# Transformer layers of one core: 1024-column steps with four tiles in flight, and one summed product turned for the queries

## The chip, the cores and the metric

The kernel runs on one core of a Trainium2 chip. The metric is the device time of one execution in microseconds, as a median of several runs. PE is TensorE, DVE is VectorE, ACT is ScalarE, POOL is GpSimd and SP is the engine that issues the transfers.

## The reference

`x` has shape (1, 2048, 128), all in float32. A first attention (16 heads of 8, causal over 2048 tokens) is followed by a stack of six layers; both sit between layer norms and additions. The six layers are what the change is about:

```python
def attn_layer(x, Wqkv, qs, ksc, Wo):                 # x: (1, 2048, 128), 16 heads of 64
    q, k, v = split(x @ Wqkv)                         # 128 -> 3 * 1024
    q = l2norm(q) * qs;  k = l2norm(k) * ksc
    q = q * cos * scale + rotate_half(q) * sin * scale
    k = k * cos * inv + rotate_half(k) * sin * inv    # inv = 1 / scale
    out = local_attention(q, k, v)                    # windows of 32, each sees itself and the one before
    return out @ Wo                                   # 1024 -> 128

def ffn_layer(x, g, bln, W1, b1, W2, b2):
    xn = layernorm(x) * g + bln
    a, gate = split(xn @ W1 + b1)                     # 128 -> 2 * 341
    return a * gelu(gate) @ W2 + b2

for i in range(6):
    x = attn_layer(shift_tokens(x), ...) + x
    x = ffn_layer(shift_tokens(x), ...) + x
```

`shift_tokens` takes the upper 64 channels from the token before.

## The kernel before, in words

The first attention takes some 540 us and is not touched, nor is the stage after it (its output, two layer norms), except that its loads of the first layer's weights are grouped otherwise. The stage of the six layers is written engine by engine: each engine has one queue of instructions in an order written out by hand, and semaphores tie them together. `run_slots` walks over all layers. A layer is four chunks (512 tokens each) of four slots (one tile of 128 tokens each). Slot n (`count_of`) works on several tiles at once, in stages: "qk" of tile n, "turn" of tile n-1, "attend" of n-2 and "out" of n-3. "ffn" is the MLP of the chunk before: its normalisation in slot 2 of a chunk and all the rest in slot 3.

The work of a tile, with the lines of the profile:

- ACT copies the shifted tile to `xs` (L1217, L1218). PE projects it in 512-column banks `pj` (L1385): m = 0, 1 queries, 2, 3 keys, 4, 5 values.
- ACT takes each bank of queries and keys twice, squared (`squares`, L1224) and as it is (`raw`, L1227). DVE sums the squares per head (`ssum`, L1086) and clamps them (L1088). POOL raises them to the power -0.5 (`rnorm`, L1043).
- DVE multiplies `raw` by `rnorm` to `qk_n` (L1095) and this by the cosine table to `prod_c` (L1101) and by the sine table, halves swapped, to `prod_s` (L958). For m = 3 the sine product is POOL's. POOL also makes the table `tab` (L1037).
- PE turns both products with the identity (L1402), 128 columns at a time, and adds them in PSUM: `prod_c` with start, `prod_s` with stop, into `tb`. ACT copies them out to `qbd` (L1241) and `kt` (L1250), and makes the halo of the keys (L1258).
- PE makes scores in `sb` (mask L1413, 64 small matmuls L1421). DVE: maximum `smax` (L1110), subtraction `ssx` (L1113). ACT: exponential (L1263). DVE: sum (L1118), reciprocal (L1120), product `wprobs` (L1123).
- PE turns the probabilities into `ub` (L1434), ACT copies them to `ptbd` (L1270), PE multiplies with the values (L1451), which lie in `v_even` and, moved by 32 rows by a transfer of the SP queue, in `v_odd`. ACT copies to `ot` (L1277), PE projects it out (L1460), DVE adds the stream to `Z` (L1129).
- The MLP of four tiles: shift (L1283, L1284), turn (L1469), statistics (L1135, L1140), rows (L1148), turn back (L1475), `xn` (L1290), three pairs of features (L1488) with GELU (L1296) and product `hid` (L1156), output (L1495), addition to `Y` (L1163).

In a plain slot PE's order is: scores of n-2, projection of n's queries, output projection of n-3, then turn m = 0, 1, values' projection, turn m = 2, 3 (all of n-1), turn of the probabilities of n-2, keys' projection of n, values of n-2. The scores and the turn of their probabilities so are in one slot. DVE's order is: softmax in, first half of softmax out, rotation of keys of n-1 around the Z addition of n-3, second half of softmax out, then sums and rotation of n.

Of the kernel before, what the change touches and what calls it, by code (L numbers as in the profile page):

```python
# [45 lines left out]
def sandwich_kernel(nc, x_in, w_attn, w_proj, wqkv, q_scale, k_scale, wo, ln_g, ln_b, w1, b1, w2, b2,  # L46
# [35 lines left out]
    with outer:  # L82
# [97 lines left out]
        with ExitStack() as ctx:  # L180
# [492 lines left out]
        wqk_loaded, wv_loaded, wo_loaded, ffn_loaded = (  # L673
            sem(x) for x in ("wqk_loaded", "wv_loaded", "wo_loaded", "ffn_loaded"))


        with o_stack, ExitStack() as ctx:
# [16 lines left out]
            with nc.Block() as block:  # L694
                @block.sync
                def _(sp):
                    for m in range(QKC + 2):
                        cols = slice(m * BANK, (m + 1) * BANK)
                        sp.dma_start(wqkv_sb[:, cols], wqkv[0, :, cols]).then_inc(wqk_loaded if m < QKC else wv_loaded, 16)
# [111 lines left out]
        with ExitStack() as ctx:  # L811
            sb, ps, sem2 = alloc(ctx)
            SIN_ON_GPSIMD = (3,)
            FFN_LOADS = 4 + 3 * NF

# [9 lines left out]
            xs = [sb(f"xs{s}", [P, P]) for s in range(2)]  # L825
            tab = [sb(f"tab{s}", [P, 4, DIM_HEAD]) for s in range(2)]
            squares = [sb(f"squares{m}", [P, HC, DIM_HEAD]) for m in range(QKC)]
            ssum = [sb(f"ssum{m}", [P, HC]) for m in range(QKC)]
            rnorm = [sb(f"rnorm{m}", [P, HC]) for m in range(QKC)]
            raw = [sb(f"raw{m}", [P, HC, DIM_HEAD]) for m in range(QKC)]  # L830
            qk_n = [sb(f"qk_n{m}", [P, HC, DIM_HEAD]) for m in range(QKC)]
            prod_c = [sb(f"prod_c{m}", [P, HC, DIM_HEAD]) for m in range(QKC)]
            prod_s = [sb(f"prod_s{m}", [P, HC, DIM_HEAD]) for m in range(QKC)]
            v_odd = [sb(f"v_odd{s}", [P, INNER]) for s in range(2)]
            G = PC * 2
            smax = [sb(f"smax{b}", [P, G]) for b in range(2)]
            ssx = [sb(f"ssx{b}", [P, G, 2 * WINDOW]) for b in range(2)]
            den = [sb(f"wden{b}", [P, G]) for b in range(2)]
            rden = [sb(f"wrden{b}", [P, G]) for b in range(2)]
            probs = [sb(f"wprobs{b}", [P, G, 2 * WINDOW]) for b in range(2)]  # L840
# [10 lines left out]
            pj = [ps(f"pj{b}", [P, BANK]) for b in range(2)]  # L851
            tb = [ps(f"tb{b}", [P, BANK]) for b in range(2)]
            sb_ = [ps(f"sb{b}", [P, BANK]) for b in range(2)]
            ub = [ps(f"ub{b}", [P, BANK]) for b in range(2)]


            def per(name, count):
# [22 lines left out]

            COUNT0 = 2
            ahead = {
                "gpsimd": (tabled, *rsqrted, *[sin_done[m] for m in SIN_ON_GPSIMD], f_rstd),
# [783 lines left out]
```

## Time and profile before

| | us |
|---|---|
| median of 3 runs | 2567.16 (2566.37 to 2567.49) |
| the profiled execution, its own time | 2563.93 |
| its span | 2562.1 |
| PE busy | 2347.4 |
| DVE busy | 2089.0 |
| ACT busy | 1810.9 |
| POOL busy | 1016.2 |

Busy time is that of instructions on an engine; a matmul is pipelined, so its duration is longer than the distance to the next one. PE and PEld are TensorE's matmuls and weight loads. "Granted clock" is the share of full speed that TensorE was given (1.00 is 2.4 GHz, 0.50 is 1.2 GHz).

### The profile page before, as it was taken

The numbers are of one execution on the slowest core, as the hardware profiler recorded it, in microseconds if no ns is written. First come the engines' busy times: TensorE is split into PE (matmuls) and PEld (weight loads), VectorE is DVE, ScalarE is ACT, GpSimd is POOL, SyncE is SP. The second block draws the span as 40 slices with busy tenths as digits, with TensorE's granted clock in tenths as the row PEclk, the third lists the DMA queues.
The fourth block names the chain that finished last, engine by engine and source line by source line (L and its number), as shares of the span: only waits on it lengthen the run. The fifth ranks groups of instructions, "written<-read, shape, count | busy, mean of one in ns | idle before, by whom it ended". The sixth has DMA issues, their size and how long they took to land. (4 is left out here: it accounts for less than half of the span.)

```text
span 2562.1 us, 62273 instructions
## 1 busy us (share of the span) xinstructions
PE 2347.4 (92%) x22932; PEld 1491.6 (58%) x22932; DVE 2089.0 (82%) x4208; ACT 1810.9 (71%) x3179; POOL 1016.2 (40%) x699
## 2 busy tenths in 40 slices
PE   5899999968999999999999999999999999999995
PEld 3333332235766666666666666666666666676663
DVE  6688999148988889888898888888888888898883
ACT  2355566847877777877778777777777777777771
POOL 1000000025554545545545545554545454554440
PEclk7789999989999999999999999999999999999996
DMA  5200000021100111001111011101111001110110
GB/s 129 53 15 11 11 11 1 1 81 34 34 25 25 50 35 43 25 25 50 35 35 33 25 50 35 35 26 31 44 41 35 25 26 44 47 35 25 28 30 17
DMA packets 57379, 86.92 MB, mean 34 GB/s; under 512 B 16553, under 2 KB 37863, under 8 KB 57191
## 3 DMA queue, kind: packets, MB, share of 16 engines
q1 hardware_dynamic: 57191, 84.46, 11.9%
q8 instruction: 113, 1.85, 0.3%
q14 instruction: 75, 0.61, 0.1%
HBM read 29.51 MB, written 4.19 MB: 13 GB/s over the span
## 5 line engine op out<-in xcount | busy, mean ns | idle before, releaser
L1043 POOL TENSOR_TENSOR rnorm<-ssum,minus_half 128x8 f32<-128x8 f32 x384 | 665.4, 1742 | 418.0 <-DVE ssum L1088 417.9
L1385 PE MATMUL pj<-wqkv_sb,xs 128*128 128x512 f32 x1152 | 563.1, 608 | 35.0 <-ACT raw L1227 27.1
L524 ACT ACTIVATE probs<-st 128x1024 f32<-128x1024 f32 (+3 forms) x320 | 272.2, 894 | 204.8 <-PE st L612 103.1
L453 DVE TENSOR_REDUCE mpart<-sc 128x1 f32<-128x512 f32 (+3 forms) x640 | 347.8, 604 | 76.0 <-PE sc L589 49.1
L1402 PE MATMUL tb<-ident,prod_c 128*128 128x128 f32 x1536 | 351.2, 274 | 51.6 <-issue 46.9
L958 POOL TENSOR_TENSOR prod_s<-qk_n,tab 128x512 f32<-128x512 f32 x96 | 168.8, 1758 | 533.8 <-DVE qk_n L1095 533.8
L1402 PE MATMUL tb<-ident,prod_s 128*128 128x128 f32 x1536 | 349.3, 273 | 0.0
L1385 PEld LDWEIGHTS pj<-wqkv_sb,xs 128*128 128x128 f32 x1152 | 194.7, 191 | 195.0 <-issue 145.9
L1095 DVE TENSOR_TENSOR qk_n<-raw,rnorm 128x512 f32<-128x512 f32 x384 | 263.8, 687 | 50.5 <-POOL rnorm L1043 50.2
L1086 DVE TENSOR_REDUCE ssum<-squares 128x8 f32<-128x512 f32 x384 | 260.2, 678 | 50.4 <-ACT squares L1224 50.4
L1263 ACT ACTIVATE ssx<-ssx 128x512 f32<-128x512 f32 x192 | 120.9, 630 | 227.8 <-DVE ssx L1113 227.8
L1101 DVE TENSOR_TENSOR prod_c<-qk_n,tab 128x512 f32<-128x512 f32 x384 | 265.8, 692 | 13.2
L1402 PEld LDWEIGHTS tb<-ident,prod_c 128*128 128x128 f32 x1536 | 216.5, 141 | 97.8 <-issue 93.1
L1241 ACT ACTIVATE qbd<-tb 64x512 f32<-64x512 f32 x384 | 227.3, 592 | 33.5 <-PE tb L1402 26.3
L1224 ACT ACTIVATE squares<-pj 128x512 f32<-128x512 f32 x384 | 229.2, 597 | 22.4 <-PE pj L1385 20.5
L1227 ACT ACTIVATE raw<-pj 128x512 f32<-128x512 f32 x384 | 231.3, 602 | 5.7 <-issue 5.7
L1421 PEld LDWEIGHTS sb<-kt,qbd 128*64 128x64 f32 x6144 | 204.2, 137 | 53.2 <-issue 53.1
L1402 PEld LDWEIGHTS tb<-ident,prod_s 128*128 128x128 f32 x1536 | 216.3, 141 | 31.5 <-issue 31.3
L1421 PE MATMUL sb<-kt,qbd 128*64 128x64 f32 x6144 | 231.1, 226 | 0.8 <-issue 0.8
L1270 ACT ACTIVATE ptbd<-ub 64x512 f32<-64x512 f32 x384 | 226.2, 589 | 6.9 <-PE ub L1434 2.2
L586 PE MATMUL sc<-k_rows,q_rows 72*128 72x512 bf16 (+3 forms) x640 | 207.7, 377 | 12.2 <-DVE mpart L453 4.8
L1460 PEld LDWEIGHTS ub<-ot,wo_sb 128*128 128x128 f32 x1536 | 186.3, 192 | 45.5 <-issue 45.4
(134 smaller groups left out, 4127.7 us busy)
## 6 DMA issues: line engine op xcount, KB each, us to landing
v_odd<-v_even SPq DMA_DIRECT2D x96, 384.0 KB, 3.5
v_odd<-v_even SPq DMA_DIRECT2D x96, 128.0 KB, 3.4
wqkv_sb<-in_L_ffn_Wqkv_dram SPq DMA_DIRECT2D x36, 256.0 KB, 3.5
q_rows<-q_parts SPq DMA_DIRECT2D x48, 96.0 KB
k_rows<-k_parts SPq DMA_DIRECT2D x12, 384.0 KB
wo_sb<-in_L_ffn_Wo_dram SPq DMA_DIRECT2D x6, 512.0 KB, 4.2
rot<-const_rot_dram SPq DMA_DIRECT2D x1, 2048.0 KB, 9.6
w_sb<-in_L_ffn_W_dram SPq DMA_DIRECT2D x6, 341.0 KB
```

The costliest lines, as they stand in the source:

```text
L453: v.tensor_reduce(mpart[b % 2][:, 4 * hh + ii, kc:kc + 1], sc_bank[unit_slot[k] % SC][:, 0:width(ii, kc, chunk_of(b))], AX.X, ALU.max).the ...
L524: a.activation(probs[n % 2][:, 2 * r:2 * r + 2, off:BANK], st_bank[r][:, :, off:BANK], ACT.Exp, scale=float(DK) ** -0.5).then_inc(exp_done ...
L1043: g.tensor_tensor(rnorm[m][:], ssum[m][:], minus_half[:, 0:HC], ALU.pow).then_inc(rsqrted[m], 1)
L1086: v.tensor_reduce(ssum[m][:], squares[m][:], AX.X, ALU.add).then_inc(summed[m], 1)
L1095: v.tensor_tensor(qk_n[m][:], raw[m][:], rnorm[m][:].unsqueeze(2).broadcast_to([P, HC, DIM_HEAD]), ALU.mult).then_inc(normed[m], 1)
L1101: v.tensor_tensor(prod_c[m][:], qk_n[m][:], tab[s][:, k, :].unsqueeze(1).broadcast_to([P, HC, DIM_HEAD]), ALU.mult).then_inc(cos_done[m], 1)
L1224: a.activation(squares[m][:], pj[m % 2][:].rearrange("p (h d) -> p h d", h=HC), ACT.Square).then_inc(squared[m], 1)
L1227: a.activation(raw[m][:], pj[m % 2][:].rearrange("p (h d) -> p h d", h=HC), ACT.Copy).then_inc(copied[m], 1)
L1241: last = a.activation(qbd[rows, m * PC:(m + 1) * PC, :, h, :], tb[m % 2][rows, :].rearrange("p (a w q) -> p a w q", a=PC, w=NW), ACT.Copy)
L1385: pe.matmul(pj[m % 2][:], xs[s][:], wqkv_sb[:, m * BANK:(m + 1) * BANK], start=True, stop=True).then_inc(proj_full[m], 1)
L1402: last = pe.matmul(tb[m % 2][:, a * P:(a + 1) * P], src[m][:].rearrange("p h d -> p (h d)")[:, a * P:(a + 1) * P], ident[:], start=(k == 0 ...
L1421: last = pe.matmul(sb_[b][64 * g:64 * g + 64, col:col + 2 * WINDOW], qbd[:, pair, win, :, :].rearrange("p h q -> p (h q)"), kt[s][:, pair, ...
```

## The change

1. All steps of 512 columns in the layers become steps of 1024: `pj`, `tb`, `sb` and `ub` are one tensor of two banks each instead of two of one bank. Queries are p = 0, keys p = 1, values p = 2. One instruction of DVE, ACT or POOL does what two did; `ssum` and `rnorm` hold queries and keys together (32 columns), so that a tile has one clamp and one power instead of four of each.
2. `raw` has two buffers (the second one in `yrow`, which is free at that time), `xs` has four.
3. Both sine products are POOL's. For the queries DVE then adds `prod_s` to `prod_c`, and PE turns the sum alone: 8 matmuls instead of 16. Keys are turned as before.
4. The stages move: qk of tile n, rotation of n-1, turn, scores and softmax, and the projection of values of n-2, and turn of probabilities, values and output of n-3. The probabilities that slot n turns were made in the slot before.
5. The MLP lags one chunk more and is spread over the four slots. It uses the banks of the scores, no longer `pj` and `tb`. Slot 0: statistics, rows, turn back. Slot 1: feature pairs 0 and 1. Slot 2: pair 2 and output. Slot 3: addition to Y, shift and turn of the next chunk. A run has one chunk more for it at the end.
6. Weights are loaded in three pieces of 512 KB instead of six of 256 KB.

The core of the diff:

```diff
-            COUNT0 = 2
+            COUNT0 = 6
-                    def power(n, m):
-                        g.wait_ge(clamped[m], done(n))
-                        g.wait_ge(normed[m], done(n - 1))
-                        g.tensor_tensor(rnorm[m][:], ssum[m][:], minus_half[:, 0:HC], ALU.pow).then_inc(rsqrted[m], 1)
+                    def power(n):
+                        g.wait_ge(clamped, done(n))
+                        for p in range(2):
+                            g.wait_ge(normed[p], done(n - 1))
+                        g.tensor_tensor(rnorm[:].rearrange("p k h -> p (k h)"), ssum[:].rearrange("p k h -> p (k h)"),
+                                        minus_half[:, 0:2 * HEADS], ALU.pow).then_inc(rsqrted, 1)
...
+                    def add_products(n):
+                        v.wait_ge(cos_done[0], done(n))
+                        v.wait_ge(sin_done[0], done(n))
+                        v.tensor_tensor(prod_c[0][:], prod_c[0][:], prod_s[0][:], ALU.add).then_inc(added, 1)
...
+                    def turn_probs(n):
+                        pe.wait_ge(prob_made, done(n))
+                        pe.wait_ge(pv_taken, done(n - 1))
+                        pe.wait_ge(z_made, done(n - 1))
```

The order of each engine in a slot, as the new `chunk` functions have it (k is the slot of the chunk):

```
POOL  [k=0: ffn_power]  sines(n-1, queries)  sines(n-1, keys)  make_table(n)  power(n)
DVE   [k=0: ffn_stats] [k=3: add_ffn]  rotate(n-1, 0)  [k=0: ffn_rows] [k=1: hidden 0] [k=2: hidden 2]
      rotate(n-1, 1)  add_products(n-1)  [k=1: hidden 1]  sums(n, 0)  sums(n, 1)  clamp(n)
      soft_in(n-2)  soft_out(n-2)  add_stream(n-3)
ACT   shift_tile(n)  halo(n-2)  [k=1: ffn_scale]  take_q(n-2)  [k=1: gelu 0] [k=2: gelu 2]
      take_pt(n-3)  take_qk(n, 0)  take_k(n-2)  [k=1: gelu 1]  [k=3: ffn_shift]
      take_o(n-3)  take_qk(n, 1)  exps(n-2)  take_v(n-2)
PE    turn_qk(n-2, 0)  [k=1: feature 0] [k=2: feature 2]  turn_probs(n-3)  project(n, 0)
      turn_qk(n-2, 1)  [k=1: feature 1]  values(n-3)  project(n, 1)  scores(n-2)
      project_out(n-3)  project(n-2, 2)  [k=0: ffn_turn_back] [k=2: ffn_out] [k=3: ffn_turn]
SP    shift_values(n-2); at a layer's start weights p = 0, 1 before it in slot 0, p = 2 after it in slot 1
```

## Rows read from the trace of the kernel before

**Rows 1.** The page's busy time: us, share of the span, instructions.

```profile
PE 2347.4 (92%) x22932; PEld 1491.6 (58%) x22932; DVE 2089.0 (82%) x4208; ACT 1810.9 (71%) x3179; POOL 1016.2 (40%) x699
```

**Rows 2.** Order of time on DVE, the Z additions: start us, duration us.

```profile
626.06 0.28 DVE L1129 TENSOR_TENSOR Z<-ub,Y 128x128 f32<-128x128 f32 x1
...
698.86 0.28 DVE L1129 TENSOR_TENSOR Z<-ub,Y 128x128 f32 x1
...
1423.48 0.28 DVE L1129 TENSOR_TENSOR Z<-ub,Y 128x128 f32 x1
...
1503.23 0.29 DVE L1129 TENSOR_TENSOR Z<-ub,Y 128x128 f32 x1
...
1528.29 0.29 DVE L1129 TENSOR_TENSOR Z<-ub,Y 128x128 f32<-128x128 f32 x1
...
1545.81 0.28 DVE L1129 TENSOR_TENSOR Z<-ub,Y 128x128 f32<-128x128 f32 x1
...
2467.01 0.28 DVE L1129 TENSOR_TENSOR Z<-ub,Y 128x128 f32 x1
```

**Rows 3.** Order of time on DVE in a plain slot.

```profile
1534.18 0.69 DVE L1095 TENSOR_TENSOR qk_n<-raw,rnorm 128x512 f32<-128x512 f32 x1 [1.01 <-POOL rnorm L1043]
...
1535.52 0.68 DVE L958 TENSOR_TENSOR prod_s<-qk_n,tab 128x512 f32<-128x512 f32 x1
```

**Rows 4.** Order of time on PE in a plain slot: starts of blocks.

```profile
1526.96 0.27 PE L1402 MATMUL tb<-ident,prod_c 128*128 128x128 f32 x1
...
1528.71 1.88 PE L1385 MATMUL pj<-wqkv_sb,xs 128*128 128x512 f32 x4
...
1532.17 1.04 PE L1434 MATMUL ub<-ident,wprobs 128*128 128x128 f32 x8
1533.05 1.88 PE L1385 MATMUL pj<-wqkv_sb,xs 128*128 128x512 f32 x4
1534.86 0.34 PE L1451 MATMUL ub<-ptbd,v_odd 128*64 128x64 f32 x4
...
1536.88 0.39 PE L1413 MATMUL sb<-wmask,ident_bf 128*128 128x512 bf16 x1
...
1539.78 1.98 PE L1385 MATMUL pj<-wqkv_sb,xs 128*128 128x512 f32 x4
```

**Rows 5.** ACT: groups by shape (busy us, mean ns), and a switch of tables.

```profile
L524 ACT ACTIVATE probs<-st 128x1024 f32<-128x1024 f32 x224 | 218.5, 1022 | 138.2 <-PE st L607 100.5 <-PE st L612 36.7
...
1506.16 1.28 ACT L1296 ACT_TABLE_LOAD   x1
1507.46 0.69 ACT L1296 ACTIVATE gate<-pj,b_col 114x512 f32<-114x512 f32 x1
```

**Rows 6.** POOL: groups by line, busy us and mean ns.

```profile
L1043 POOL TENSOR_TENSOR rnorm<-ssum,minus_half 128x8 f32<-128x8 f32 x384 | 665.4, 1742 | 418.0 <-DVE ssum L1088 417.9
...
L958 POOL TENSOR_TENSOR prod_s<-qk_n,tab 128x512 f32<-128x512 f32 x96 | 168.8, 1758 | 533.8 <-DVE qk_n L1095 533.8
...
L1037 POOL TENSOR_TENSOR tab<-rot,qk_scales 128x256 f32 (+1 forms) x96 | 112.3, 1170 | 6.4 <-DVEq L899 6.4
...
L1053 POOL TENSOR_TENSOR frstd<-frstd,minus_half 128x4 f32<-128x4 f32 x24 | 25.8, 1074 | 26.9 <-DVE frstd L1143 26.8
```

**Rows 7.** TensorE's clock: stretches (column PEclk) in the first slots, and PE's idle.

```profile
606.00:608.00 2.00, 1.63 (x3) 0.50 (x2) 1.93 (x4) 1.99 (x5) 0.00 (x0) 0.77 0.02 4
608.00:610.00 2.00, 2.00 (x7) 1.11 (x6) 1.97 (x4) 1.94 (x5) 0.51 (x1) 0.50 0.00 0
610.00:612.00 2.00, 1.44 (x11) 1.22 (x10) 1.93 (x5) 1.13 (x3) 2.00 (x2) 0.87 0.13 41
...
605.70 1.13 PE L1385 MATMUL pj<-wqkv_sb,xs 128*128 128x512 f32 x2 [1.62 <-ACT raw L1227]
607.19 2.07 PE L1385 MATMUL pj<-wqkv_sb,xs 128*128 128x512 f32 x2 [0.37 <-ACT raw L1227]
```

**Rows 8.** Transfers of the values' shift: KB each, median us from issue to landing.

```profile
v_odd<-v_even SPq DMA_DIRECT2D x96, 384.0 KB, 3.5
```

More of the change, by code:

```diff
@@ new lines, in chunk @@
+                            if mlp and k == 1:
+                                hidden(f, 0)
+                            if mlp and k == 2:
+                                hidden(f, 2)
+                            if "rotate" in stages:
+                                rotate(n - 1, 1, 1 - s)
+                                add_products(n - 1)
+                            if mlp and k == 1:
+                                hidden(f, 1)
+                            if "qk" in stages:
+                                sums(n, 0)
+                                sums(n, 1)
+                                clamp(n)
@@ new lines, in scores @@
+                    def scores(n, first, s):
+                        pe.wait_ge(sc_taken, done(n - 1))
+                        which = 0 if first else 1
+                        for r in range(2):
+                            pe.matmul(sb_[:, r * BANK:(r + 1) * BANK], ident_bf[:],
+                                      wmask[:, which:which + 1, :].broadcast_to([P, BANK // P, P]),
+                                      start=True, stop=False, skip_group_check=True)
+                        for p in range(2):
+                            pe.wait_ge(turn_taken[p], done(n))
+                        pe.wait_ge(halo_made, done(n))
+                        for pair in range(PAIRS):
@@ L1499, in chunk @@
                     def chunk(l, c, slots):
-                        f, _ = ffn_chunk(l, c)
+                        f = ffn_count(l, c)
                         for k, stages in enumerate(slots):
                             n, s = count_of(l, c, k), k % 2
-                            qk, turn, attend = (x in stages for x in ALL[:3])
-                            norm, mlp = ("ffn" in stages and k == x for x in (2, 3))
-                            after = f - 1 if k == 0 else None
+                            qk, attend, out = (x in stages for x in ("qk", "attend", "out"))
+                            mlp, norm = MLP in stages, NORM in stages and k == 3
@@ L1516, in chunk @@
-                                project(n, 1, s)
-                            if "out" in stages:
+                                    pe.wait_ge(w_loaded[0], (l + 1) * 16)
+                                project(n, 0, k)
+                            if attend:
+                                turn_qk(n - 2, 1)
+                            if mlp and k == 1:
+                                feature(f, 1)
+                            if out:
+                                values(n - 3, s ^ 1)
```

703 lines of the change are left out of this document (307 added, 396 removed).

## The prediction

> **What bounds the kernel now.** I read the page's busy shares first: PE is busy 92% of the span and DVE 82% [rows 1], so neither can be called the bound from shares alone. Next the starts of the Z addition, which comes once per tile of 128 tokens and so marks the pace [rows 2]. From 698.86 to 2467.01 us run 22 chunks of four tiles, 80.4 us each; one chunk without a layer boundary takes 79.75 us (1423.48 to 1503.23), so five boundaries cost 1768.15 - 22 x 79.77 = 13 us together. Inside a chunk a slot without MLP takes 17.52 us (1528.29 to 1545.81) and the slot that holds the whole MLP takes 25.06 us (1503.23 to 1528.29).
>
> The order of time on DVE then shows a plain slot with one hole: 1.01 us for rnorm from POOL [rows 3]. So 16.5 us of DVE work plus this wait set 17.52, while PE's own work is a little less. From the starts on PE [rows 4] I take PE's blocks for one tile: 16 turn matmuls 1.75 (1526.96 to 1528.71), a pair of projections 1.72, or 1.81 when small matmuls follow, turning the probabilities 0.88, values 2.02, scores 2.90. The output projection has 16 matmuls of the turn's size: about 1.78. One tile: 32 turn matmuls 3.5, three pairs 5.2, and 0.9 + 2.0 + 2.9 + 1.8, 16.3 us.
>
> **The change, priced.** A DVE operation costs 0.285 us at 128 columns and 0.685 at 512 [rows 2, 3], so 1.04 ns a column: 1.22 us at 1024, and the next one, if it needs nothing of this one, starts about 0.08 us before its end. Merging pairs saves about 0.15 us each. DVE also loses the three sine products (3 x 0.61 in pitch) and gets one add of 1024 columns (1.14). In sum DVE's work in a plain slot falls from 16.5 to about 13.8: 2 x (1.25 + 1.14) rotate, 1.14 add, 2.4 + 0.2 sums and clamp, 2.45 maximum and subtraction, 1.24 + 0.24 + 1.15 + 0.2 for sum, reciprocal, product and Z. PE loses 8 turn matmuls a tile, 0.87 us. ACT takes about 1.02 us for 1024 columns [rows 5]; with twelve such steps, two short ones and the halo it works some 13 us a slot, with room.
>
> POOL gets both sine products at 1024 columns and one power of 32 columns. Sine: 1.17 at 256 and 1.76 at 512 columns [rows 6] give 2.94 by that slope, 3.5 by doubling; I take 3.2, since the two forms differ. Power: 1.07 at 4 columns and 1.74 at 8 give 5.75 at 32; four of today's would be 6.97, a flat price 1.74. I take 5.75. With the table 1.17, POOL works 13.3 us a slot.
>
> None of these sums is the new pace, because the order makes a ring. TensorE's queue is in order; in a slot it now runs: turn queries, turn probabilities of tile n-3, project queries, turn keys, values, project keys, scores of n-2, output projection, project values. The probabilities that it turns early in one slot come from the scores made late in the slot before. Around the ring, with 0 where PE starts to turn probabilities:
> PE 0.88 + 1.72 + 1.75 + 2.02 + 1.81 + 2.90, and 0.08 to the modelled end: 11.16. DVE maximum and subtraction 0.04 + 1.255 + 1.225: 13.68. ACT's exponential 0.04 + 1.06: 14.78. DVE sum, reciprocal, product 0.03 + 1.24 + 0.24 + 1.15, then Z, for which this turn waits too, 0.285: 17.75. Semaphore and weight load about 0.3: **18.05 us a slot**, more than today's 17.52. Output projection and projection of values lie under the softmax (11.1 to 14.7), as do the queries' turn (to 15.6) and the MLP work put there. Today the softmax had 1.81 + 1.78 + 1.75 + 1.72 + 1.75 = 8.8 us of other PE work between scores and turn, so there was no such ring.
>
> What else must fit in 18.05: keys' squares are copied after the project of keys (8.3 to 9.3), their sum and clamp on DVE end at 10.8, power on POOL ends at 16.9, before rotation begins at 17.8. The margin is 0.9, plus 1.3 that DVE has before it would wait for the squares anyway; only a power above about 7.9 us would bind. DVE is at the scores 0.35 us before they end, so its savings buy nothing more. The shifted values (SP queue) are issued after the copy of values at 15.8 and needed 6.7 us later, at 4.4 of the next slot; they land in 3.5 [rows 8]. Four xs buffers only let values be projected two slots late.
>
> The MLP is now spread. Slot 0: statistics and rows add 2.6 us to DVE (end of clamp 11.0): hidden, 18.05. Slot 1: ACT must finish shift, halo and xn before the first feature pair (17.8), so turning the probabilities starts 1.5 late, and the second feature pair stands on the ring, 1.72: 21.3. Slot 2: the third pair is under the softmax, but table load and GELU come ahead of ACT's copy of probabilities [rows 5], values 0.7 late: 18.75. Slot 3: the MLP's output matmuls just fill the hole: 18.1. Sum 76.2, and 0.1 for a table load at the loop's head: **76.3 us a chunk against 79.77, minus 3.5**. So the gain is not the removed work as such. Today's chunk is four plain slots plus 7.5 for the MLP slot (25.06 - 17.52) and 2.15 for the slot with the statistics (79.77 - 25.06 - 3 x 17.52); these 9.7 become 4.1, and the ring costs 4 x 0.53 on top.
>
> The rest: the first slots have power and rotation in series without cover. Per tile 14.5, 14.5 and then 1024-wide steps before the first Z: 643 instead of 626.06 [rows 2], plus 17. The second chunk takes 4 x 18.05 instead of 72.8, minus 0.6. Boundaries the same 13: on the SP queue the first 512 KB wait behind the values' shift of slot 3, as four pieces of 256 KB do now. Of the tail (2562.1 - 2467.0 = 95.1) the last MLP and the stage after it keep their chain; the chunk ahead thins out in both, four slots in the new with one to three stages (15 + 17 + 11 + 5), about what it takes now: minus 1.5, an estimate. Sum: 17 - 0.6 - 22 x 3.5 - 1.5 = -62: span 2500, own time 2502.
>
> **TensorE's clock.** The hole ahead of turning probabilities is about 1.9 us in slots 3 to 0 and 0 to 1, longer than any of a steady chunk today. At 604 to 607 two holes of 1.62 and 0.37 us were followed by 1.2 GHz: granted shares 0.77, 0.50 and 0.87 over three stretches of 2 us [rows 7] lose 1.7 us of PE's work. Holes of 0.8 us a slot cost nothing. The new ones lie close under the one that fell: I take one fall in three chunks, 22 / 3 x 1.7 = 12. At none it is 0; at one for each of 44 holes, 75.
> Forecast for the profiled execution 2514; the runs' median stands 3 us above it now, which I leave inside the range.
>
> A rule that would cost time: the Trainium skill, ScalarE: Activation LUTs, What ACT_TABLE_LOAD costs, puts a switch of table set at 1283 ns plus 1380 ns of drain. The change goes from two switches a chunk to four. The row shows the load in 1.28 us and GELU starting 0.02 us after its end [rows 5]: no drain. By the page slot 2 would get 1.4 us more, some 30 us in all (2544); by the row nothing more than I counted.
>
> **Rivals.**
> (a) The ring binds and the clock mostly holds: 2480 to 2545, around 2514. Chance 0.62.
> (b) PE alone is the bound (softmax hidden, no ring): 4 x 15.4 + 8.7 = 70.3 a chunk, minus 208, and 15 more at the start: 2371. (8.7 is three feature pairs of 1.72, an output of six passes at 0.43, and two turns of 0.44.) Only if the order let PE go past the wait; chance 0.04. A milder case, a ring 0.4 us shorter and no falls: 2465 to 2480, chance 0.14.
> (c) Slower. The clock falls after the holes of every chunk: two falls and a late exponential. It decides from 62 / (22 x 1.7) = 1.7 falls a chunk; at two and a half, 2502 + 22 x 4.2 = 2595. Speaks for it: [rows 7]. Against: each hole is shorter than the 1.99 us there, and PE is busy for 14 us after it. Chance 0.08.
> (d) POOL becomes the ring: power costs 6.97 and sines 3.5, both stretched by DVE's reads. Alone still inside the margin; above 7.9, each further us costs 4 a chunk, 88 in all; at 8.5: 2555. It decides for slower from 7.9 + 62 / 88 = 8.6. Chance 0.08.
> (e) Costs of (c) or (d) that meet the gain within 5 us: 0.04.
>
> **Numbers.** The measure can tell about 0.2%, 5 us. Faster: (a), (b) and half of (d), 0.86; same 0.04; slower 0.10. Range 2465 to 2555: from the shorter ring to (d)'s 8.5 us.
>
> **What would show it.** Right: Z starts 18.0, 21.3, 18.8, 18.1 us apart; PE's only steady idle stands before the turn of probabilities and ends with Z; DVE waits for nothing of POOL; rnorm at 5.8, prod_s at 3.2 us. Wrong: DVE idle on rnorm (POOL), PE shares at 0.5 in steady chunks (clock), values waiting for ptbd in all slots (ACT), or a Z pace of 17 or less (no ring).

## Result: slower by 3.8%, because VectorE is held by GpSimd's sine products

| | before | changed |
|---|---|---|
| median, us | 2566.76 (4 runs, 2563.03 to 2567.49) | 2662.45 (4 runs, 2659.41 to 2663.32) |
| ratio to before | | 1.0379, 95% interval 1.0361 to 1.0397 |
| profiled execution, us | 2563.93 | 2663.32 |
| its span, us | 2562.1 | 2661.5 |
| mean granted clock | 0.970 | 0.939 |

The forecast was 2514, in a range of 2465 to 2555: the time went the other way. The page of the changed kernel has these rows for [rows 1, 6] (busy us, share of the span, instructions; then groups with busy us and mean ns):

```profile
PE 2304.2 (87%) x22164; PEld 1430.6 (54%) x22164; DVE 2155.4 (81%) x2672; ACT 1735.2 (65%) x2070; POOL 1404.6 (53%) x507
...
L961 POOL TENSOR_TENSOR prod_s<-qk_n,tab 128x1024 f32<-128x1024 f32 x192 | 646.0, 3365 | 342.4 <-DVE qk_n L1101 257.5
L1045 POOL TENSOR_TENSOR rnorm<-ssum,minus_half 128x32 f32<-128x32 f32 x96 | 520.9, 5426 | 229.2 <-DVE ssum L1094 229.2
...
L1114 DVE TENSOR_TENSOR prod_c<-prod_c,prod_s 128x1024 f32<-128x1024 f32 x96 | 325.0, 3385 | 0.0
...
L1106 DVE TENSOR_TENSOR prod_c<-qk_n,tab 128x1024 f32<-128x1024 f32 x192 | 235.2, 1225 | 50.5 <-issue 37.4
```

DVE should have had less to do than before (2089.0) and has more. Two groups of the same shape, both with two inputs in SBUF, stand side by side: the cosine product takes 1225 ns, and the addition 3385 ns, with no idle ahead of it. It is not waiting for `prod_s` in the sense of a semaphore; the instruction itself is long.

The Z additions, which mark the pace as in [rows 2] (start us, duration us; the 1st, 5th and 93rd of 96):

```profile
658.08 0.28 DVE L1137 TENSOR_TENSOR Z<-ub,Y 128x128 f32<-128x128 f32 x1
...
737.01 0.28 DVE L1137 TENSOR_TENSOR Z<-ub,Y 128x128 f32<-128x128 f32 x1
...
2573.59 0.28 DVE L1137 TENSOR_TENSOR Z<-ub,Y 128x128 f32 x1
```

| | before | changed | difference | forecast |
|---|---|---|---|---|
| to the 5th Z | 698.86 | 737.01 | +38.2 | +16.4 |
| 22 chunks | 1768.15 | 1836.58 | +68.4 | -77, and 12 for the clock |
| tail | 95.1 | 87.9 | -7.2 | -1.5 |
| span | 2562.1 | 2661.5 | +99.4 | -62, and 12 for the clock |

So the chunks hold the miss: 83.5 us each, where 76.3 and the boundaries' 0.6 were forecast. One chunk without a disturbance has slots of 19.95, 20.80, 20.80 and 19.28 us (k = 3, 0, 1, 2), 80.8 in sum. Of the 6.6 us of miss in an average chunk, 80.8 - 76.3 = 4.5 belong to the pace itself, and some 2 to disturbances: the first slot of a layer takes 23.2 to 24.5 us, and in four layers the first slot of the third chunk, where the outer loop jumps back, takes 24.9 to 25.6.

The slot k = 2 of one chunk of the changed kernel, from its second cosine product on, order of time on DVE (start us, duration us, idle before and what ended it):

```profile
1458.04 1.23 DVE L1106 TENSOR_TENSOR prod_c<-qk_n,tab 128x1024 f32<-128x1024 f32 x1
1459.18 3.39 DVE L1114 TENSOR_TENSOR prod_c<-prod_c,prod_s 128x1024 f32<-128x1024 f32 x1
1462.49 2.33 DVE L1088 TENSOR_REDUCE ssum<-squares 128x16 f32<-128x1024 f32 x2
1464.93 0.18 DVE L1094 TENSOR_SCALAR ssum<-ssum 128x32 f32<-128x32 f32 x1
1465.02 1.22 DVE L1119 TENSOR_REDUCE smax<-sb 128x16 f32<-128x1024 f32 x1
1466.27 1.22 DVE L1122 TENSOR_TENSOR ssx<-sb,smax 128x1024 f32<-128x1024 f32 x1
1468.62 1.22 DVE L1127 TENSOR_REDUCE wden<-ssx 128x16 f32<-128x1024 f32 x1 [1.12 <-ACT ssx L1261]
1469.87 0.25 DVE L1129 RECIPROCAL wrden<-wden 128x16 f32<-128x16 f32 x1
1470.16 1.22 DVE L1132 TENSOR_TENSOR wprobs<-ssx,wrden 128x1024 f32<-128x1024 f32 x1
1471.30 0.28 DVE L1137 TENSOR_TENSOR Z<-ub,Y 128x128 f32 x1
```

In these rows DVE's only gap above 0.11 us is the 1.12 us for the exponential. Its sum over the whole slot (1452.02 to 1471.30, 19.28 us) is the 13.8 us of the forecast, plus 2.17 for the addition (its pitch is 3.31, not 1.14), 0.51 for a normalization of 1.73 us, 0.67 for the `hid` product of slot 2, and idle of 0.91 (for GELU, ahead of `hid`) and 1.12: 19.18. Here DVE's queue, not the ring through PE, sets the pace. Slot 1 is another case: its 20.80 us are the same in e1 below, where the addition is not held.

What holds the addition is seen from POOL's rows beside DVE's. Slot 0 of the same kernel, POOL:

```profile
1494.76 3.32 POOL L961 TENSOR_TENSOR prod_s<-qk_n,tab 128x1024 f32<-128x1024 f32 x1 [0.49 <-DVE qk_n L1101]
1499.23 3.40 POOL L961 TENSOR_TENSOR prod_s<-qk_n,tab 128x1024 f32<-128x1024 f32 x1 [1.16 <-DVE qk_n L1101]
```

and DVE:

```profile
1494.63 1.23 DVE L1106 TENSOR_TENSOR prod_c<-qk_n,tab 128x1024 f32<-128x1024 f32 x1
1495.77 1.36 DVE L1156 TENSOR_SCALAR xr<-sb,mv,frstd 128x128 f32<-128x128 f32 x4
1497.05 2.11 DVE L1101 TENSOR_TENSOR qk_n<-yrow,rnorm 128x1024 f32<-128x1024 f32 x1
1499.19 1.23 DVE L1106 TENSOR_TENSOR prod_c<-qk_n,tab 128x1024 f32<-128x1024 f32 x1
1500.33 3.38 DVE L1114 TENSOR_TENSOR prod_c<-prod_c,prod_s 128x1024 f32<-128x1024 f32 x1
```

POOL's first sine product ends at 1498.08 and the normalization at 1499.16; the second ends at 1502.63 and the addition at 1503.71: each 1.08 us after POOL, although the one began 1.03 us and the other 2.30 us before POOL's end. A DVE operation with two inputs in SBUF and 1024 columns that starts while POOL's product runs is as long as what is left of that product, plus 1.08 us: so it is for all 96 additions and for all 91 normalizations that start so (1.08 to 1.09). The cosine product at 1499.19 started 0.04 us before POOL's instruction: it keeps its 1.23 us, and POOL's takes 3.40, where the shortest of the 192 takes 2.64. Of these two, whichever comes second waits. The Trainium skill, SBUF — State Buffer, section "SBUF: two separate sides", has this as a lock: GpSimd and a VectorE operation with two SBUF inputs claim one pair of ports, the first holds it for its whole instruction and the other blocks. These rows agree with it.

### The profile page after: what moved, and what is told of

Its sections match the earlier page's. It is cut to its first block and busy times, and to the rows that moved or that the text cites. A ratio compares the mean times of both kernels' runs of the same rounds, so it can differ in the third digit from the quotient of the medians.

```text
span 2661.5 us, 55885 instructions
## 1 busy us (share of the span) xinstructions
PE 2304.2 (87%) x22164; PEld 1430.6 (54%) x22164; DVE 2155.4 (81%) x2672; ACT 1735.2 (65%) x2070; POOL 1404.6 (53%) x507
## 5 line engine op out<-in xcount | busy, mean ns | idle before, releaser
L961 POOL TENSOR_TENSOR prod_s<-qk_n,tab 128x1024 f32<-128x1024 f32 x192 | 646.0, 3365 | 342.4 <-DVE qk_n L1101 257.5
L1045 POOL TENSOR_TENSOR rnorm<-ssum,minus_half 128x32 f32<-128x32 f32 x96 | 520.9, 5426 | 229.2 <-DVE ssum L1094 229.2
L1114 DVE TENSOR_TENSOR prod_c<-prod_c,prod_s 128x1024 f32<-128x1024 f32 x96 | 325.0, 3385 | 0.0
L1363 PE MATMUL tb<-ident,prod_c 128*128 128x128 f32 x1536 | 284.4, 281 | 29.6 <-issue 16.4
L1106 DVE TENSOR_TENSOR prod_c<-qk_n,tab 128x1024 f32<-128x1024 f32 x192 | 235.2, 1225 | 50.5 <-issue 37.4
L1226 ACT ACTIVATE squares<-pj 128x1024 f32<-128x1024 f32 x192 | 196.6, 1024 | 102.0 <-PE pj L1347 100.1
L1088 DVE TENSOR_REDUCE ssum<-squares 128x16 f32<-128x1024 f32 x192 | 226.0, 1206 | 15.6 <-ACT squares L1226 15.6
L1241 ACT ACTIVATE qbd<-tb 64x1024 f32<-64x1024 f32 x192 | 194.4, 1012 | 34.9 <-PE tb L1363 33.8
L1268 ACT ACTIVATE ptbd<-ub 64x1024 f32<-64x1024 f32 x192 | 195.1, 1016 | 31.5 <-PE ub L1395 29.7
L607 PE MATMUL st<-q_rows,k_rows 75*128 75x512 bf16 (+3 forms) x640 | 190.3, 365 | 19.0 <-DMA q_rows<-nm 16.6
L1410 PE MATMUL ub<-ptbd,v_odd 128*64 128x64 f32 x3072 | 190.2, 226 | 17.8 <-ACT ptbd L1268 17.8
```

The lines of the kernel that those rows point to most:

```text
L961: eng.tensor_tensor(dst[:, :, ::-1, :], src, table.broadcast_to([P, HEADS, 2, DIM_HEAD // 2]), ALU.mult).then_inc(sin_done[p], 1)
L1045: g.tensor_tensor(rnorm[:].rearrange("p k h -> p (k h)"), ssum[:].rearrange("p k h -> p (k h)"), minus_half[:, 0:2 * HEADS], ALU.pow).then ...
L1088: v.tensor_reduce(ssum[:, p, :], squares[p][:], AX.X, ALU.add).then_inc(summed[p], 1)
L1106: v.tensor_tensor(prod_c[p][:], qk_n[p][:], tab[s][:, 2 * p, :].unsqueeze(1).broadcast_to([P, HEADS, DIM_HEAD]), ALU.mult).then_inc(cos_do ...
L1114: v.tensor_tensor(prod_c[0][:], prod_c[0][:], prod_s[0][:], ALU.add).then_inc(added, 1)
L1226: a.activation(squares[p][:], src, ACT.Square).then_inc(squared[p], 1)
```

## Experiments

Two theories were open after this reading. **Held**: DVE's addition costs what POOL's sine product has left, and moved clear of it the ring of the forecast appears. **Other costs**: the addition is slow by itself (it writes over its input), the clock falls into the new holes, or the ring was priced wrong. Slots are given as k = 3, 0, 1, 2, from Z to Z in undisturbed chunks. Ratios are to the kernel before, run on the same chip.

### e1_add_late: the addition behind the softmax's subtraction

```diff
                                 rotate(n - 1, 1, 1 - s)
-                                add_products(n - 1)
...
                                 soft_in(n - 2)
+                                add_products(n - 1)
                                 soft_out(n - 2)
```

> The add of the queries' products on DVE comes after the softmax's subtraction instead of right after the rotation, so POOL runs its power of 32 columns beside it and no longer a sine product. Theory A (DVE and POOL hold each other up when both stream long operands from SBUF): the add falls from 3.38 to about 1.25 us, it lies under the exponential (1.13 us of wait today), DVE's slot falls by 3.3 us and the ring through TensorE takes over: slots of 18.1 to 21.3 us, a chunk of about 77.5, 2545 us. Theory B (the add of two full 1024-column operands costs 3.38 by itself, in place or from its addresses): it stays 3.38, stands in the ring, slots of 20.3 or more, 2650 to 2700 us.

Measured: 2565.95 us (2563.15 to 2573.8), ratio 1.0005 (0.9993 to 1.0017), span 2561.3. The move alone takes away all of the loss. Slots 18.71, 18.25, 20.80, 18.50: 76.26 us a chunk, where the forecast of the ring was 76.3. Order of time on DVE of this kernel:

```profile
1491.69 1.23 DVE L1119 TENSOR_REDUCE smax<-sb 128x16 f32<-128x1024 f32 x1
1492.94 1.23 DVE L1122 TENSOR_TENSOR ssx<-sb,smax 128x1024 f32<-128x1024 f32 x1
1494.09 1.22 DVE L1114 TENSOR_TENSOR prod_c<-prod_c,prod_s 128x1024 f32<-128x1024 f32 x1
1495.29 1.22 DVE L1127 TENSOR_REDUCE wden<-ssx 128x16 f32<-128x1024 f32 x1
1496.55 0.25 DVE L1129 RECIPROCAL wrden<-wden 128x16 f32<-128x16 f32 x1
1496.83 1.22 DVE L1132 TENSOR_TENSOR wprobs<-ssx,wrden 128x1024 f32<-128x1024 f32 x1
```

and on POOL:

```profile
1491.83 5.43 POOL L1045 TENSOR_TENSOR rnorm<-ssum,minus_half 128x32 f32<-128x32 f32 x1 [2.20 <-DVE ssum L1094]
```

The addition takes 1.22 us and fills the gap in which DVE waited 1.12 us for the exponential, so it costs DVE's queue next to nothing: the sum behind it starts 0.03 us after the exponential's end. It starts inside POOL's power (94 of the 96 do) and isn't held by it, nor is `wprobs`, also with two inputs in SBUF. By the rule of the Trainium skill as told above such a GpSimd operation would hold them too; here the sine product does and the power does not, and the measurement decides. The other way round the power is held: the one that starts behind an addition, at 605.66 us, takes 6.34 us instead of 5.43.

The keys' normalizations are still held in e1 (2.21 us on average, those of the queries 1.22). That seems to cost nothing there: DVE then waits some 2 us for the keys' squares anyway, and e13 below, where these are shorter, can't be told from e8.

But 22 chunks take 2476.16 - 721.43 = 1754.7 us, 79.8 each, not 76.3: 77 us lie in disturbed chunks, where 25 (13 and 12) were forecast. That is a second miss.

### e2_no_add: no addition, PE turns both products as before

```diff
-                                add_products(n - 1)
...
-                        parts = (prod_c,) if p == 0 else (prod_c, prod_s)
+                        parts = (prod_c, prod_s)
```

> The add is taken out and TensorE turns both products of the queries again (16 matmuls instead of 8), all else as changed. If the add is what made the kernel slow: DVE's slot falls by 3.3 us, the 0.87 us more on TensorE lie in the hole ahead of the turn of probabilities, ring of 18.1 us in a plain slot, a chunk of 76.5 to 78, 2520 to 2550 us. If the ring or the clock made it slow and the add only filled a wait: within 20 us of the changed kernel's 2662.

Measured: 2559.78 us (2545.46 to 2567.04), ratio 0.9986 (0.9969 to 1.0002). Slots 19.57, 18.26, 20.80, 18.50: 77.1. PE's eight further matmuls a tile (0.87 us in the forecast) show in slot 3 alone, by 19.57 - 18.71 = 0.86; in the others they lie in the hole ahead of the turn of the probabilities. The addition, where it is not held, is worth 0.9 us a chunk, and no measurable part of the whole.

### e3_add_waits: the addition waits for the keys' sine product

```diff
                         v.wait_ge(sin_done[0], done(n))
+                        v.wait_ge(sin_done[1], done(n))
```

> DVE's add waits until POOL has made the keys' sine product too, so that only POOL's table can run beside it. Theory A: the add's own time is 1.25 to 1.8 us, after a wait of about 1 to 2.3 us; the kernel's time stays near 2662. Theory B: the add stays 3.38 and the kernel gets slower by about 1.5 us a slot, 2780.

Measured, one profiled run: 2737.53 us, where the theory of the hold had put some 2662. The addition's mean falls to 1632 ns, and idle of 225.8 us before it, for POOL's `prod_s`, appears. The mean stays above 1.22 us since POOL's table product (0.74 us at 1508.86) begins ahead of it: the addition from 1509.04 takes 1.64 us and ends, once more, 1.08 us after POOL's instruction. The time of the hold has turned into a wait, and the whole is slower still: (156.6 + 225.8) us for the 96 additions against 325.0.

### e4_out_of_place: the sum goes to another buffer

```diff
-                        v.tensor_tensor(prod_c[0][:], prod_c[0][:], prod_s[0][:], ALU.add)...
+                        v.tensor_tensor(qk_n[0][:], prod_c[0][:], prod_s[0][:], ALU.add)...
```

> The add writes to the buffer of qk_n instead of over its own first operand; TensorE turns that buffer. Same place beside the keys' sine product. Theory A: 3.38 us as before. Theory B in the form 'in place is slow': 1.25 us and a kernel near 2550.

Measured, one profiled run: 2713.03 us, addition 3383 ns. That the addition writes over its input is not the cause. The run is slower than the changed kernel since `qk_n` is now free only after the turn (idle of DVE's normalizations for PE: 50.9 + 109.4 us).

### e7_before_with_add: the addition alone, in the kernel before

For m = 0 and 1 DVE adds the two products of 512 columns, and PE turns the sum. DVE makes both products there, so that POOL isn't in it.

```diff
+                        if m < 2:
+                            v.wait_ge(cos_done[m], done(n))
+                            v.wait_ge(sin_done[m], done(n))
+                            v.tensor_tensor(prod_c[m][:], prod_c[m][:], prod_s[m][:], ALU.add).then_inc(added[m], 1)
```

> The kernel before, with this one part of the change alone: DVE adds the queries' two products (512 columns each, beside POOL's power, not beside a sine product) and TensorE turns the sum. The add should take 0.69 us as other 512-column operations; DVE's chain sets the plain slot, so each slot gets 2 x 0.68 longer: 17.5 to about 18.9, 125 us slower (2690). If TensorE were the bound of the kernel before: up to 80 us faster.

Measured: 2720.22 us (2718.61 to 2722.33), ratio 1.06 (1.0571 to 1.0628). The addition takes 693 ns, the plain price of 512 columns, and the plain slot goes from 17.52 to 19.11 us: DVE's work sets the pace there, and the additions with the idle ahead of them (133.0 and 20.4 us in all, for 96 tiles) cost it 1.6. With the addition in a place where DVE is the bound, even its plain price makes a slower kernel.

### e12_sine_quarters: the changed kernel with each sine product in four instructions

The addition keeps its first place; POOL's product of 1024 columns is given as four of 256. This tells a hold for the length of an instruction from two engines that share a bandwidth.

```diff
-                eng.tensor_tensor(dst[:, :, ::-1, :], src, table...)
+                for q in range(4):
+                    hs = slice(q * HEADS // 4, (q + 1) * HEADS // 4)
+                    last = eng.tensor_tensor(dst[:, hs, ::-1, :], src[:, hs, :, :], table...)
```

> The changed kernel, with each of GpSimd's sine products given as four instructions of 256 columns instead of one of 1024; nothing else differs, VectorE's addition keeps its place. Theory H (an operation of VectorE with two inputs in SBUF is held until the GpSimd instruction that runs at that moment is over, and then takes its own time): the addition falls from 3.38 us to between 1.1 and 2.0 us, the queries' and keys' normalization to between 1.1 and 2.0; the plain slot falls from 19.95 us to between 18.3 and 19.0, and the kernel to 2560 to 2600 us (as with the addition moved behind the softmax, 2566), if four starts cost GpSimd no more than 0.3 us in sum. Theory S (the two engines share a bandwidth while both read, whatever the instructions' sizes): the addition stays at 3.2 to 3.5 us, and the time at 2650 to 2680 us. A third outcome: GpSimd's quarters are now held behind VectorE's operations in turn, and the sine product as a whole grows beyond 4.5 us.

Measured: 2587.12 us (2585.48 to 2599.5), ratio 1.0098 (1.0069 to 1.0126), so 75 us less than the changed kernel, from a split that adds instructions and takes no work away. Its tiles (duration in ns: shortest, median, longest):

```profile
L963 POOL TENSOR_TENSOR prod_s<-qk_n,tab x768: 714/735/1772, 594.1 to 2505.3; 128x256 f32<-128x256 f32 x192
...
L1109 DVE TENSOR_TENSOR prod_c<-qk_n,tab x192: 1224/1226/1660, 594.0 to 2500.1; 128x1024 f32<-128x1024 f32 x192
L1117 DVE TENSOR_TENSOR prod_c<-prod_c,prod_s x96: 1658/1746/1755, 600.0 to 2502.5; 128x1024 f32<-128x1024 f32 x96
```

The addition's median is 1746 ns instead of 3384: it waits for the rest of one quarter only. By the theory of a shared bandwidth it would have stayed. The hold is for one instruction. It works both ways: a quarter takes 714 ns when nothing is in its way, 1772 at most, and 1191 on average, so the four together take 4.76 us (3.37 as one): POOL's product now waits behind DVE up to four times. Slots 3 and 2 are back at 18.71 and 18.50, slot 0 takes 19.5 to 19.8.

### e10_no_keys_sine: without the sine product of the keys

The changed kernel, addition in its first place. It leaves out the keys' sine product on POOL, and PE turns the cosine product of the keys alone (8 matmuls less), so its result is not the layer's.

```diff
-                                sines(n - 1, 1, 1 - s)
...
-                        parts = (prod_c,) if p == 0 else (prod_c, prod_s)
+                        parts = (prod_c,)
```

> The changed kernel with its add in place, but without the keys' sine product (left out of the computation; TensorE turns only the cosine product of the keys, 8 matmuls less), so that POOL makes only the table while DVE adds. If it is POOL's sine product that holds up the add: 1.22 us (up to 1.7 beside the table) in the same place, slots about 2 us shorter, 2540 to 2570 us. If the place on DVE matters (behind the keys' cosine product): 3.38.

Measured, one profiled run: 2564.41 us. In the same place of DVE's queue, the addition takes 1213 ns: what ran beside it on POOL is gone. POOL's table product now starts earlier, and 72 of the cosine products that start during it are held in their turn (1.64 us). Slots 18.7, 19.06 to 19.4, 19.9 to 21.6, 18.5.

### e5_turn_late and e9_ring_short: a shorter ring

If the ring PE, DVE, ACT, DVE, PE sets the slot, then to turn the probabilities after the queries' and keys' work should shorten it. In e5 (e1, with the turn of the probabilities behind the keys' turn, the values behind the keys' projection, and `take_pt` behind `take_k`):

```diff
-                                turn_probs(n - 3)
...
                                 turn_qk(n - 2, 1, s)
+                                turn_probs(n - 3)
...
-                                values(n - 3, s ^ 1)
...
                                 project(n, 1, k)
+                                values(n - 3, s ^ 1)
```

> On top of the late add: TensorE turns the probabilities of n-3 after the projection of queries and the turn of keys, and projects the keys between that turn and the values; ACT copies in the same order. The ring gets shorter by those 3.5 us (0.88 + 1.8 + 0.4 wait + 2.0 + 2.9, and 6.9 of softmax: 15.0). Theory of the ring: plain slots fall from 18.2 to 18.7 us to about 15.5, where TensorE's own work is the bound, a chunk from 76.3 to about 68 to 72, and the hole ahead of the turn is gone and with it the fall of the clock: 2400 to 2470 us. Rival: DVE with POOL is the bound (power 5.4, sines 3.4 each): slots stay above 17.5 us, over 2530.

Measured: 2654.28 us (2646.19 to 2663.49), ratio 1.0332 (1.03 to 1.0364), slots 19.25, 18.39, 22.17, 19.89. ACT's copy of the values' output stands ahead of the keys' squares in its queue; PE now makes that output behind the keys' projection, so the squares come late and DVE waits for them 277.1 us between 700 and 2450 us (5.3 at most). e9 puts ACT's queue in an order that fits, on the base of e8 below:

```diff
-                                take_pt(n - 3)
...
                                 take_k(n - 2, s)
...
+                                take_pt(n - 3)
+                                take_qk(n, 1, s)
...
                                 take_o(n - 3)
-                                take_qk(n, 1, s)
                                 exps(n - 2)
```

> The late add, the inner loop written out, and the later turn of probabilities again, this time with ACT copying the keys' projection (squares and raw) before it copies the values' output. In the first try ACT waited for the values' output first, so that DVE's sums waited for the keys' squares (277 us between 700 and 2450). Theory of the ring: plain slots at 15.5 to 16.5 us instead of 18.25, a chunk of 68 to 72, 2400 to 2440 us. Rival (DVE with POOL the bound): slots of 17.5 or more, no faster than 2529.

Measured: 2577.04 us (2575.54 to 2582.05), ratio 1.005 (1.0035 to 1.0066); e8 itself is at 0.9855. Slots 19.25, 17.90, 21.65, 19.42. DVE's waits in e9, between 700 and 2450 us (us in total, times, longest):

```profile
DVE smax L1119 <- PE sb L1386: 159.5, 70, 2.4
DVE ssum L1088 <- ACT squares L1228: 72.0, 48, 2.1
```

The waits moved to the scores. The 15.5 to 16.5 us that were expected of a plain slot did not come: another chain of about the same length stands behind the ring. That it runs through ACT's queue (exponential, copy of values, shift, queries' copy, keys' turn, turn of probabilities) is a reading of the order, not shown by a run of its own.

### e6_busy_hole: PE kept busy ahead of the turn of the probabilities

```diff
+                        for _ in range(6):
+                            pe.matmul(ub[:, BANK:2 * BANK], ident_bf[:], wmask[:, 1:2, :]..., start=True, stop=True)
                         pe.wait_ge(prob_made, done(n))
```

> On top of the late add: six extra matmuls of the mask (bf16, 512 columns, about 1.9 us) into the free half of ub ahead of each turn of probabilities, so that TensorE isn't idle there. If the granted clock (0.97 between 700 and 2450 us with the late add) falls through this hole: clock back to 0.99 or 1.00 and 20 to 40 us faster than the late add (2566 to about 2535). If the clock costs nothing because it falls where nothing waits: same time, or a few us slower where the extra matmuls are late.

Measured: 2603.4 us (2597.02 to 2605.98), ratio 1.0148 (1.012 to 1.0176). The clock between 700 and 2450 us is 0.98 instead of e1's 0.97, the clock falls 15 times in the 22 chunks instead of 20, and the added matmuls are in the way in slots 1 (22.10) and 3 (19.21), where there is no hole. On balance they cost 37 us.

### e8_unrolled and e11_before_unrolled: no jump inside a layer

e1 with the loop over chunks 2 and 3 written out for every engine, and the kernel before with its loop over chunks 1 to 3 written out:

```diff
-                    with loop(eng, 2, NCH) as c:
+                    for c in range(2, NCH):
```

> On top of the late add: the inner loop over chunks 2 and 3 is written out, so that a layer has one jump back instead of three jumps. With the loop, DVE, PE and ACT start late by 2 to 4 us where a chunk's code is entered anew (idle with no releaser). If the jumps cost it: two thirds of some 12 us a layer go, 2566 to about 2530. If instructions run late because they are new (any code not just executed), the chunk that now repeats gets late as well: no gain or up to 20 us slower.

> The kernel before with its inner loop over chunks 1 to 3 written out, nothing else. Its steady chunks are as long as on code just run (79.77), so what can be gained is only the 2.6 us a layer at the jumps: 0 to 13 us faster. If code runs late on every first pass: up to 20 us slower. It tells how much of the 37 us that the same edit gave the changed kernel belongs to its new schedule.

Measured: e8 takes 2528.88 us (2523.15 to 2534.67), ratio 0.9855 (0.9823 to 0.9888), the first version that beats the kernel before. e11 takes 2557.49 us (2551.42 to 2559.19), ratio 0.9962 (0.9947 to 0.9977). Writing the loop out is worth 37 us in the new order and 9 in the old. At the jumps of e1 several engines stand still without waiting for anything the profile shows. Waits that the profile puts down so (us in total, times, longest), whole span, in e1:

```profile
DVE prod_c L1106 <- issue: 28.2, 12, 3.4
DVE stats L1143 <- issue: 16.5, 4, 4.3
PE tb L1365 <- issue: 14.8, 4, 4.0
DVE smax L1119 <- issue: 13.1, 5, 2.8
```

and in e8:

```profile
DVE prod_c L1106 <- issue: 19.3, 7, 5.0
...
PE tb L1365 <- issue: 3.6, 1, 3.6
DVE stats L1143 <- issue: 3.3, 1, 3.3
```

The largest row, `prod_c`, is no standstill. At each of these waits POOL's sine product of the keys, which waits for PE's turn of the keys as `prod_c` does, is released by PE and starts 0.08 us after `prod_c`: DVE waited for that turn, e8's 5.0 us at a layer's start among them. The other rows stay without a cause in the trace, nine waits of DVE and four of PE in e1. They stand where the outer loop jumps back (four times) and, on `smax`, in the last slot of a layer's first chunk. One place is left in e8, behind the end of the loop.

e8's 22 chunks take 1717.95 us, 78.1 each against 76.2 undisturbed, 41 us in all. A wait of PE for the layer's weights is left at the start of each of five layers, 17.0 us in all, 4.5 at most; the slots there hold 27 of the 41 us. The end of the loop holds 5, and falls of the clock alone 9 (see the clock below).

### e13_unrolled_quarters: e8 with the sine products in quarters

> The version with the addition behind the softmax and the inner loop written out (2528.9 us), with each of GpSimd's sine products given as four instructions of 256 columns. Theory H: the addition stands clear of the sine product already, so only the keys' normalization (1.62 to 1.81 us each) gets shorter, to 1.2 to 1.6; it lies outside the ring of the slot, so the time moves by less than 0.5%: 2518 to 2535 us. Theory S: the normalization doesn't change; 2526 to 2532 us. If four instructions cost GpSimd over 1 us more than one, the addition waits for the product, and the time rises above 2540 us in either theory.

Measured: 2525.03 us (2513.91 to 2529.45), ratio 0.9837 (0.981 to 0.9864). The keys' normalization falls from 2.22 to 1.52 us on average, and buys nothing that can be measured, since DVE waits for the squares behind it: the intervals of e8 and e13 overlap, and they cannot be told apart. With the addition clear of the sine products the split has no more to repair.

## Why the prediction was wrong, step by step

**What bounds the kernel now**, and the reading of [rows 2 to 4]: nothing in the runs speaks against it. e7 bears it out: 1.6 us more of DVE's time a tile (153.4 us of additions and idle ahead of them, over 96) became 1.6 us more of slot.

**DVE's sum, "one add of 1024 columns (1.14)": the step that failed.** Measured: 3.385 us in duration, 3.31 in pitch, because it starts while POOL makes the keys' sine product. e1 (1.215 us for all 96, elsewhere), e10 (1.21 in its place, product left out) and e12 (1.75 with quarters) show it; e4 excludes that it is slow because it writes over its input, and e7 finds an addition at its plain price. Normalizations pay as well (3.40, 1.73 and 2.11 us in slots 3, 2 and 0, where 1.25 was put). With these the sum of DVE is above the ring's 18.05 us in slots 3, 2 and 0, and the ring, on which the forecast of 76.3 rested, is hidden there.

**Why it was missed.** The trace of before held it. One sine product in four was POOL's, of 512 columns, and beside it ran `wprobs`. POOL and then DVE in the kernel before:

```profile
1504.20 1.78 POOL L958 TENSOR_TENSOR prod_s<-qk_n,tab 128x512 f32<-128x512 f32 x1 [5.29 <-DVE qk_n L1095]
```

```profile
1505.71 0.81 DVE L1123 TENSOR_TENSOR wprobs<-ssx,wrden 128x512 f32<-128x512 f32 x1
```

It ends 0.54 us after POOL's product, and takes 0.81 us, where the cosine product of the same shape takes 0.69. A surplus of 0.12 us looked like nothing. It was the last piece of a hold: `wprobs` started 0.27 us before POOL's end. And the prices in [rows 6] had the hold in them. The table product, behind such a `wprobs`, takes 1.18 us there and 0.73 in e1. The power of 8 columns takes 1.64 us, or 2.05 where a normalization runs as it starts (94 of 384), which makes the mean of 1.74. The new order starts the addition 2.30 us before POOL's end, and the surplus is 2.2 us. Rival (d) spoke of POOL's sines as "stretched by DVE's reads", that is, the hold in one direction, on the engine with a margin. No rival had it in the other direction, on the engine without.

**The ring, 18.05 us, and the slots 18.05, 21.3, 18.75, 18.1:** near, once the addition is out of the way. e1 and e8 have 18.25, 20.80, 18.50 and 18.71, and PE's steady wait of 1.89 us ahead of the turn of the probabilities ends with Z, as forecast. That the sum is 76.26 against 76.2 is partly luck: the slots are off by +0.2, -0.5, -0.25 and +0.6, and it cancels. What failed of it is the step from the ring to its rival (b): a shorter ring (e5, e9) gives no shorter slot.

**POOL:** sine 3.2 us assumed, 3.37 measured (2.64 alone); power 5.75 assumed, 5.43 measured; with the prices that no hold has touched, 1.01 us at 4 columns and 1.64 at 8, the same line gives 5.42. Both inside the margin. "DVE waits for nothing of POOL" is true of semaphores, and so the sign was a bad one: the hold shows as duration.

**"Boundaries the same 13":** failed. e1's chunks have 77 us over 22 times 76.26, of which e8 takes away 36; the old order loses 13, and its inner loop written out gives back 9. In e1 24 us lie in the first slot of five layers, where PE waits for the weights, 27 in the second and fourth slots there, and 20 where the outer loop jumps back: there PE stands still for 3.5 to 4.0 us, the clock falls, and the slot is 3.8 to 4.4 us longer. Why engines stand still there was not taken apart.

**The clock, "one fall in three chunks", 12 us:** it came, and about in that size. The kernel before has a granted clock of 1.00 from 690 to 2467 us; in the 22 chunks of e8 the clock falls to 0.50 thirteen times, for 3.4 to 10.2 us. Seven falls stand at layer starts and behind the end of the loop. Six stand in chunks with no jump and no wait for weights, at the hole ahead of the turn of the probabilities or up to 1.4 us behind it, and make their chunk 1.3 to 1.5 us longer, 8.7 in all. One of them, order of time on PE and the stretches around it (length, busy us of PE, PEld, DVE, ACT, POOL, granted clock, DMA share, GB/s):

```profile
1114.17 1.42 PE L1397 MATMUL ub<-ident,wprobs 128*128 128x128 f32 x8 [1.96 <-DVE Z L1137]
...
1112.00:1114.70 2.70, 0.74 (x7) 0.56 (x6) 2.63 (x8) 2.65 (x5) 1.05 (x1) 1.00 0.59 164
1114.70:1118.10 3.40, 3.40 (x9) 1.85 (x8) 3.23 (x9) 2.25 (x3) 2.51 (x2) 0.50 0.07 24
1118.20:1133.00 14.80, 13.62 (x183) 10.32 (x181) 12.77 (x15) 9.22 (x12) 11.47 (x4) 1.00 0.02 6
```

The hole alone does not decide it. In the same run a hole of 1.89 us, ending at 1660.14, has no fall behind it:

```profile
1640.00:1660.00 20.00, 17.88 (x205) 13.04 (x203) 17.75 (x18) 15.47 (x21) 13.20 (x5) 1.00 0.15 41
1660.00:1680.00 20.00, 18.23 (x201) 12.99 (x202) 19.36 (x29) 14.54 (x18) 14.47 (x6) 1.00 0.26 69
```

In the changed kernel the clock falls 32 times in the 22 chunks. Eight times a slot 1 with such a fall, where PE waits 2.27 us for `xn`, is 1.7 us longer than its 20.80; all slots with a fall and without a jump or a wait for weights are 16 us longer together. It falls too where PE stands still at a jump, as here, where the outer loop jumps back:

```profile
1404.97 1.97 PE L1363 MATMUL tb<-ident,prod_c 128*128 128x128 f32 x8 [3.99 <-issue]
...
1400.00:1410.00 10.00, 5.65 (x22) 4.57 (x23) 4.30 (x14) 6.08 (x8) 3.23 (x1) 0.68 0.31 62
```

So the clock is a part of the disturbances, but rival (c) was not the cause of the loss: moving the addition alone took it away, with the clock at 0.97 in e1's chunks against 0.96 in the changed kernel. e6, which filled one of the holes, took away five falls and lost more than that.

**The start, +17:** the measured +38.2 contains the first four Z to Z steps at 19.7 us (18.05 in the forecast, 6.7 us in all), a stage of the layers that begins 4.7 us later (the part ahead of it is the same; over the profiled runs here that start varies from 572.8 to 586.5 us), and some 10 us between that start and the first Z, 5 of which are gone in e1. **ScalarE's table loads,** where the row was preferred to what the Trainium skill, ScalarE: Activation LUTs, What ACT_TABLE_LOAD costs, states: right. In slot 2 of e1 a load starts 0.02 us behind the copy ahead of it, at 1480.99 us, takes 1.28, and GELU starts 0.02 us after its end. No drain is seen, and the slot takes 18.50 us (18.75 forecast).

## What to carry to other kernels

Before work is moved to GpSimd, lay its rows beside VectorE's in order of time: an operation of VectorE with two inputs in SBUF that starts during a GpSimd product lasts until that product is over and then about its own time, and it shows as a longer instruction, not as a wait. Price such a pair by overlap, put the two-input operation where VectorE waited anyway or beside work of GpSimd that was seen not to hold it, and if neither can be done, cut GpSimd's instruction in pieces. When one shape has two durations in a trace, find out why before the duration enters a sum, even if the surplus is 0.12 us. And where the profile names nothing that a wait ended with, look at what another engine, waiting for the same thing, was released by.

## What the hardware showed that was not expected

- The hold is per instruction and goes by who comes first: addition 3.38 us against a product in one instruction, 1.75 against quarters, 1.21 to 1.22 against none; POOL's product 2.64 us alone and 3.37 on average.
- POOL's power of 32 columns (5.43 us) does not hold VectorE: 94 of e1's 96 additions start inside it, and all take 1.211 to 1.217 us. But a VectorE operation with two inputs in SBUF holds the power's start (6.34 us in e1, once; 2.05 instead of 1.64 at 8 columns in the kernel before).
- VectorE operations with one large input in SBUF pass beside a sine product: in e1 93 sums of the squares start during one and take 1.21 us. The small clamp `ssum` (32 columns, one input) does not: the 15 that start during the table product take 0.41 to 0.60 us instead of 0.18.
- At jumps of the program DVE and PE stood still for up to 4.3 and 4.0 us with nothing to wait for in the trace (e1).
- A hole of 1.9 to 2.0 us in TensorE's work, once in a slot of 18 us, was followed by a fall to half the clock in some chunks of e8 and not in others, and such a fall made the chunk 1.3 to 1.5 us longer.
- Writing out a loop of two turns was worth 1.4% here.
